# A two-layer kernel: loads and v's first gathers re-queued on the sync engine, gelu moved ahead of the first scores, condition groups one chunk later, identity tables on ScalarE

**Trace summary.** How to read it: one execution, slowest core, us unless ns; L and a number is a source line. 1 busy time by engine, 2 the same in 40 slices (tenths; PEclk the granted TensorE clock), 3 DMA queues, 4 the chain that set the end, 5 groups by cost and what they waited for, 6 DMA issues and landing times.

```text
span 467.6 us, 13150 instructions
## 1 busy us (share of the span) xinstructions
PE 396.0 (85%) x4294; PEld 311.1 (67%) x4294; DVE 325.0 (70%) x1548; ACT 242.7 (52%) x1200; POOL 194.2 (42%) x498
## 2 busy tenths in 40 slices
PE   4769987989689997999899899999999999888652
PEld 3557766766344456787788788788788788676432
DVE  4476888585222457677787888888888888785664
ACT  2433433433315565556666666666666666543343
POOL 3335667577400344523633623623633632633000
PEclk9578999899989997555555555555555555555555
DMA  7411111011100000000000000000000000000000
GB/s 208 98 15 20 19 24 22 14 25 25 17 0 1 0 2 2 1 1 2 2 1 3 1 2 15 2 3 11 0 0 11 0 0 13 4 1 11 2 0 34
DMA packets 26997, 7.16 MB, mean 15 GB/s; under 512 B 21208, under 2 KB 26272, under 8 KB 26944
## 3 DMA queue, kind: packets, MB, share of 16 engines
q1 hardware_dynamic: 25072, 6.16, 5.9%
q10 hardware_dynamic: 1872, 0.34, 0.4%
HBM read 4.38 MB, written 2.10 MB: 14 GB/s over the span
## 4 chain that ended last, share of the span: by engine, by line
PE 50%; DVE 26%; issue 8%; ACT 7%; DMA 5%; SPq 3%; ACTq 1%; POOL 0%; DVEq 0%
PE psum L687 9%; PE psum L667 6%; PE psum L658 4%; PE psum L677 4%; PE psum L601 3%; SPq L222 3%; DMA v_dram<-kv 3%; DVE rh_hi L1371 2%; ACT g_r L942 2%; DVE hg_lo L1416 2%; DVE hg_hi L1412 2%; PE psum L695 2%; DVE rh_lo L1375 2%; PE psum L668 2%; PE psum L705 2%
## 5 line engine op out<-in xcount | busy, mean ns | idle before, releaser
L381 POOL TENSOR_TENSOR fac_a<-root,inv_a 128x64 f32<-128x64 f32 x16 | 5.1, 321 | 139.2 <-DVE inv_a L1316 139.2
L664 PE MATMUL psum<-hg_hi,w_lo 128*128 128x16 f16 x254 | 47.4, 191 | 7.8 <-DVE hg_hi L1412 7.1
L942 ACT ACTIVATE g_r<-psum 128x16 f32<-128x16 f32 x128 | 23.6, 185 | 57.8 <-PE psum L668 57.1
L321 POOL TENSOR_TENSOR kbd<-kv,kmask 128x1024 f32<-128x1024 f32 x16 | 32.8, 2049 | 43.8 <-issue 15.1
L962 ACT ACTIVATE add<-psum 128x16 f32<-128x16 f32 x128 | 23.7, 185 | 44.6 <-PE psum L668 41.8
L664 PEld LDWEIGHTS psum<-hg_hi,w_lo 128*128 128x128 f16 x254 | 33.0, 130 | 20.4 <-DVE hg_hi L1412 18.8
L667 PE MATMUL psum<-hg_lo,w_lo 128*128 128x16 f16 x254 | 38.2, 184 | 7.8 <-DVE hg_lo L1416 2.5
L1371 DVE TENSOR_TENSOR rh_hi<-g_r,hg 128x16 f16<-128x16 f32 x127 | 22.8, 180 | 30.0 <-ACT g_r L942 27.9
L665 PE MATMUL psum<-hg_hi,w_hi 128*128 128x16 f16 x254 | 43.1, 174 | 0.0
L951 ACT ACTIVATE h_rnn<-psum,b_rnn 128x16 f32<-128x16 f32 x128 | 35.7, 279 | 12.0 <-PE psum L668 11.9
L1412 DVE TENSOR_TENSOR_SCAN hg_hi<-keep,add 128x32 f16<-128x32 f32 x128 | 29.1, 227 | 17.5 <-ACT add L962 13.7
(11 more groups left out here) (215 smaller groups left out, 1387.6 us busy)
## 6 DMA issues: line engine op xcount, KB each, us to landing
v_c<-v_dram SPq DMA_DIRECT2D x120, 8.0 KB, 1.8
out_t<-x_all SPq DMA_DIRECT2D x8, 128.0 KB, 1.9
v_dram<-kv SPq DMA_DIRECT2D x15, 64.0 KB, 1.6
x_all<-in_x SPq DMA_DIRECT2D x3, 256.0 KB, 4.9
w_ff<-in_w_ff SPq DMA_DIRECT2D x1, 512.0 KB, 7.3
w_rec<-in_w_rec SPq DMA_DIRECT2D x1, 256.0 KB, 6.4
w_qkv<-in_w_qkv SPq DMA_DIRECT2D x1, 192.0 KB, 2.7
x_all<-in_x SPq DMA_DIRECT2D x1, 192.0 KB, 4.2
```

The lines of the kernel that those rows point to most:

```text
L664: pe.matmul(ps, w_lo[:, w, :], hi, start=False, stop=False, skip_group_check=True)
L942: act.activation(g_r[:, :], gate(0, odd)[:, cols], ACT.Sigmoid).then_inc(g_rs, 1)
```

**Timings so far.**

| | before |
|---|---|
| median of 3 runs | 465.76 us (463.39 to 469.06) |
| the profiled execution: time, span | 469.38 us, 467.6 us |
| busy PE / PEld / DVE / ACT / POOL | 396.0 / 311.1 / 325.0 / 242.7 / 194.2 us |
| granted TensorE clock, 0 to 7 us; 7 to 23 us; 23 to 57 us | 1.00; 0.71; 0.89 |
| the same, 57 to 86 us; 86 to 110 us; 180 us to the end | 0.94; 1.00; 0.50 |
| mean busy share of the 16 DMA engines, 0 to 7; 7 to 23; 23 to 57 us | 0.58; 0.60; 0.12 |
| VectorE's sums into x of the feed-forward's first tile, in the chain | 136.43 us |

**Task.**

```python
x = x + L0_attn(L0_cond(cond_1024, x), ...)     # the stage that the diff touches
x = x + L0_ffn(L0_cond2(cond_1024, x, ...), ...)
x = x + L1_attn(L1_cond(x, cond_1024, ...), ...)
x = x + L1_ffn(L1_cond2(x, cond_1024, ...), ...)

def L0_cond(query, values):                     # the "condition": softmax over the batch
    weights = einsum('bd,bsd->bs', query, values) / sqrt(D)
    return values * softmax(weights, axis=0)[..., None]

def L0_attn(query, ...):                        # 16 heads of 8; attention among the 16
    ...                                         # batch members of one time step
    probs = softmax(einsum('sbhd,tbhd->bhst', q, k) * scaling)
    return einsum('bhst,tbhd->sbhd', probs, v) @ out_weight.T

def L0_cond2(cond, x, W, W_proj, b_proj):
    u = gelu(cond @ W_proj + b_proj)            # the "gate gelu"
    return (u @ W[:D])[:, None, :] + einsum('bnd,dc->bnc', x, W[D:])

# L0_ffn: two linear layers, weights rounded to 8 bits and back, plus a low-rank term.
# L1_cond and L1_cond2: recurrences over 128 time steps (tanh; gated).
# L1_attn: a complex linear scan that needs the inverse of a 64 x 64 complex matrix V.
```

**Patch.**

- On the sync engine the start-up queue holds the first loads of x, w_qkv, the masks and w_o; then the wait for v's first write and its eight gathers (before: on ScalarE's queue), then one more load of x. The other 24 loads are issued within the loop, up to three after the gathers of chunks 1 to 9. c2_w and c2_b are issued by ScalarE. Two new semaphores split the wait for w_qkv and for the identity from that for the masks.
- The first matmul and the gelu of the gate (with its function tables) come after the exponential of group 0.
- The groups 2, 3 and 4 of the condition are each made one chunk later; the magnitudes of w_ff, their maxima and the splitting of the biases follow.
- VectorE's three products of the identity by a constant (two_i) become three ScalarE activations in iteration 5.

```diff
...
 NEWTON_COUNTS = (20, 1, 1, 4)
 NEWTONS = sum(NEWTON_COUNTS)
 GROUPS = ((0, 128), (128, 384), (512, 512), (1024, 512), (1536, 512))
-GROUP_AT = {0: 2, 3: 3, 6: 4}
+GROUP_AT = {1: 2, 4: 3, 7: 4}
 RSQRT_MAGIC = float(0x5f3759df)
 RSQRT_STEPS = 3
 QMAX = 127.0
...
         g_s = sb("g_s", [128, 2 * CH])
 
 
-        ld_c, ld_w, ld_u, ld_att, ld_ff, ld_v, ld_rec, ld_l1, ld_b = (
-            sem(n) for n in ("ld_c", "ld_w", "ld_u", "ld_att", "ld_ff", "ld_v", "ld_rec", "ld_l1", "ld_b"))
+        ld_c, ld_w, ld_u, ld_qkv, ld_id, ld_att, ld_ff, ld_v, ld_rec, ld_l1, ld_b = (
+            sem(n) for n in ("ld_c", "ld_w", "ld_u", "ld_qkv", "ld_id", "ld_att", "ld_ff", "ld_v", "ld_rec", "ld_l1", "ld_b"))
         ld_x = [sem("ld_x" + str(g)) for g in range(len(GROUPS))]
         zeros_set, q_setup, h0_set, s_div = (sem(n) for n in ("zeros_set", "q_setup", "h0_set", "s_div"))
         (c_prod, c_sum, c_max, c_sub, c_exp, c_tot, c_rec, c_wts) = (
...
                 at = slice(first, first + n)
                 sp.dma_start(x_all[:, at], d["x"][:, at]).then_inc(ld_x[g], 16)
 
+            def load_last(first):
+
+                loads = ((w_rnn[:, :], "w_rnn"), (w_ax[:, :, :], "w_ax"), (w_out2[:, :], "w_out2"),
+                         (v_ri[:, :, :], "v_ri"), (h0_ri[:, :], "h0_ri"), (w_gx[:, :, :], "w_gx"),
+                         (b_gx[:, :, :], "b_gx"), (b_rnn[:, :], "b_rnn"), (w_q[:, :], "w_q"),
+                         (b_q[:, :], "b_q"), (w_in[:, :], "w_in"), (b_in[:, :], "b_in"),
+                         (w1[:, :], "w1"), (b1[:, :], "b1"), (w2[:, :], "w2"),
+                         (b2[:, :], "b2"), (w_y[:, :], "w_y"), (b_y[:, :], "b_y"))
+                for dst, src in loads[first:first + 3]:
+                    sp.dma_start(dst, d[src]).then_inc(ld_l1, 16)
+
             load_x(0)
-            for dst, src in ((w_qkv[:, :, :], "w_qkv"), (kmask[:, :], "kmask"), (w_o[:, :], "w_o"),
-                             (vmask[:, :], "vmask")):
-                sp.dma_start(dst, d[src]).then_inc(ld_att, 16)
+            sp.dma_start(w_qkv[:, :, :], d["w_qkv"]).then_inc(ld_qkv, 16)
+            sp.dma_start(kmask[:, :], d["kmask"]).then_inc(ld_att, 16)
             load_x(1)
-            for dst, src in ((c2_w[:, :, :], "c2_w"), (c2_b[:, :], "c2_b")):
-                sp.dma_start(dst, d[src]).then_inc(ld_u, 16)
+            sp.dma_start(vmask[:, :], d["vmask"]).then_inc(ld_att, 16)
+            sp.dma_start(w_o[:, :], d["w_o"]).then_inc(ld_att, 16)
             load_x(2)
+            sp.wait_ge(s_vd0, 16)
+            v_blocks(sp, 0, s_vc0)
             load_x(3)
-            load_x(4)
-            sp.dma_start(w_ff[:, :, :], d["w_ff"]).then_inc(ld_w, 16)
-            for dst, src in ((a_ff[:, :], "a_ff"), (b_ff[:, :], "b_ff"), (bias_ff[:, :], "bias_ff")):
-                sp.dma_start(dst, d[src]).then_inc(ld_ff, 16)
-            sp.dma_start(w_rec[:, :, :], d["w_rec"]).then_inc(ld_rec, 16)
-            for dst, src in ((w_rnn[:, :], "w_rnn"), (w_ax[:, :, :], "w_ax"),
-                             (w_out2[:, :], "w_out2"), (v_ri[:, :, :], "v_ri"), (h0_ri[:, :], "h0_ri"),
-                             (w_gx[:, :, :], "w_gx"), (b_gx[:, :, :], "b_gx"), (b_rnn[:, :], "b_rnn"), (w_q[:, :], "w_q"),
-                             (b_q[:, :], "b_q"), (w_in[:, :], "w_in"), (b_in[:, :], "b_in"), (w1[:, :], "w1"),
-                             (b1[:, :], "b1"), (w2[:, :], "w2"), (b2[:, :], "b2"), (w_y[:, :], "w_y"),
-                             (b_y[:, :], "b_y")):
-                sp.dma_start(dst, d[src]).then_inc(ld_l1, 16)
 
             for c in range(1, NCH):
                 par = c % 2
...
                 if c >= 2:
                     sp.wait_ge(s_vbd, c - 1)
                 v_blocks(sp, par, s_vc)
+                if c == 1:
+                    sp.dma_start(w_ff[:, :, :], d["w_ff"]).then_inc(ld_w, 16)
+                if c == 2:
+                    load_x(4)
+                    sp.dma_start(w_rec[:, :, :], d["w_rec"]).then_inc(ld_rec, 16)
+                if c == 3:
+                    for dst, src in ((a_ff[:, :], "a_ff"), (b_ff[:, :], "b_ff"), (bias_ff[:, :], "bias_ff")):
+                        sp.dma_start(dst, d[src]).then_inc(ld_ff, 16)
+                if 4 <= c < 10:
+                    load_last(3 * (c - 4))
 
             sp.wait_ge(split_b, 5)
             for part in range(3):
...
             sp.wait_ge(stored, 16 * (NCH // 2))
 
         LAST = NCH // 2 - 1
-        W_LOADS, U_LOADS, ATT_LOADS, FF_LOADS, V_LOADS, L1_LOADS = 16 * 1, 16 * 2, 16 * 5, 16 * 3, 16 * 2, 16 * 18
+        W_LOADS, U_LOADS, ATT_LOADS, FF_LOADS, V_LOADS, L1_LOADS = 16 * 1, 16 * 2, 16 * 3, 16 * 3, 16 * 2, 16 * 18
 
         @block.gpsimd
         def _(pool):
...
                     v_heads(c, par)
                 if 4 <= c < 6:
                     split_recurrent(c - 4)
-                if 8 <= c < 12:
-                    split_biases(c - 8)
+                if 11 <= c < 15:
+                    split_biases(c - 11)
 
             pool.wait_ge(ld_att, ATT_LOADS)
             k_heads(0, 0)
...
 
             pe.wait_ge(ld_c, 16)
             cond_sum(0)
+            element_logits(0)
             pe.wait_ge(n_fro, 1)
             pe.matmul(bank[7][:, 0:1], ones[:, :], fro[:, 0:1], start=True, stop=True).then_inc(n_sum, 1)
 
...
                 if k == FB - 1:
                     mm.then_inc(f_pr, 1)
 
-            pe.wait_ge(ld_att, ATT_LOADS)
+            pe.wait_ge(ld_qkv, 16)
             qkv(0, 0)
             newton_t(0)
             cond_sum(1)
             newton_x(0)
-            element_logits(0)
             newton_t(1)
             pe.wait_ge(zeros_set, ZEROS)
-            pe.wait_ge(c_sub, 2)
+            pe.wait_ge(ld_id, 16)
+            pe.wait_ge(ld_att, ATT_LOADS)
             run_attention(pe, attention)
 
             def ff_step(t, j):
...
         @block.scalar
         def _(act):
             act.dma_start(cond[:, :], d["cond"]).then_inc(ld_c, 16)
+            act.dma_start(c2_w[:, :, :], d["c2_w"]).then_inc(ld_u, 16)
             for dst, src in ((a_n[:, :], "a_n"), (a_t[:, :], "a_t")):
                 act.dma_start(dst, d[src]).then_inc(ld_v, 16)
-            act.dma_start(ident[:, :], d["ident"]).then_inc(ld_att, 16)
+            act.dma_start(ident[:, :], d["ident"]).then_inc(ld_id, 16)
+            act.dma_start(c2_b[:, :], d["c2_b"]).then_inc(ld_u, 16)
             act.wait_ge(zeros_set, 1)
-            act.activation(exp_warm[:, :], ones[:, 0:1], ACT.Exp)
+            act.activation(exp_warm[:, 0:1], ones[:, 0:1], ACT.Exp)
 
             def element_gelu():
 
+                act.activation(exp_warm[:, 1:2], ones[:, 0:1], ACT.Gelu)
                 act.wait_ge(ld_u, U_LOADS)
                 act.wait_ge(u_1, 1)
                 act.activation(u_c2[:, :], bank[0][:, 0:B], ACT.Gelu, bias=c2_b[:, 0:1]).then_inc(u_g, 1)
-                act.activation(exp_warm[:, :], ones[:, 0:1], ACT.Exp)
+                act.activation(exp_warm[:, 2:3], ones[:, 0:1], ACT.Exp)
 
             def cond_exp(g):
                 first, n = GROUPS[g]
...
                     act.activation(attn_t[:, :], bank[6][:, 128:256], ACT.Copy).then_inc(s_attc, 1)
                 if c in GROUP_AT:
                     cond_exp(GROUP_AT[c])
-                if c == 1:
+                if c == 3:
                     act.wait_ge(ld_w, W_LOADS)
                     act.activation(wabs[:, :, :], w_ff[:, :, :], ACT.Abs).then_inc(w_abs, 1)
+                if c == 5:
+                    newton_tables()
+
+            def newton_tables():
+
+                act.wait_ge(ld_id, 16)
+                for s in range(1, len(NEWTON_SCALES)):
+                    act.activation(two_i[:, s, :], ident[:, :], ACT.Copy, scale=2 * NEWTON_SCALES[s]).then_inc(n_tab, 1)
 
             cond_exp(0)
+            element_gelu()
             act.wait_ge(zeros_set, ZEROS)
             kv_parts(0, 0)
             act.wait_ge(s_v, 1)
...
             q_parts(0, 0)
             newton_ev(0)
             cond_exp(1)
-            element_gelu()
-            act.wait_ge(s_vd0, 16)
-            v_blocks(act, 0, s_vc0)
 
             def ff_gelu(t, k):
                 act.wait_ge(f_fc, FB * t + k + 1)
...
                 s = sum(n >= sum(NEWTON_COUNTS[:i]) for i in range(1, len(NEWTON_COUNTS)))
                 dve.wait_ge(n_t, n + 1)
                 if s:
-                    dve.wait_ge(q_setup, len(NEWTON_SCALES))
+                    dve.wait_ge(n_tab, len(NEWTON_SCALES) - 1)
                 dve.scalar_tensor_tensor(dd[:, :], bank[7][:, 0:128], -NEWTON_SCALES[s],
                                          two_i[:, s, :], ALU.mult, ALU.add).then_inc(n_d, 1)
 
-            def newton_tables(part):
-
-                for s in range(1, len(NEWTON_SCALES)) if part else (0,):
-                    dve.tensor_scalar(two_i[:, s, :], ident[:, :], 2 * NEWTON_SCALES[s], None,
-                                      ALU.mult).then_inc(q_setup, 1)
```

(24 more changed lines are left out.)

**After the run.** The edit cost 1.2% of the run time.

The changed kernel takes 471.56 us (median of 6 executions, 469.49 to 473.35) against 466.66 us for the kernel before (median of 6, 463.39 to 469.06). The ratio is 1.0115, with a 95% interval of 1.0087 to 1.0143: 4.9 us slower.

A forecast was written before the change was run, and what follows sets the result against it. It took the attention as bound by the TensorE, VectorE and ScalarE round up to chunk 9, then the sync queue. A gain of 8 us less 3 us gave 5 us, from 465.8 to 460.8 us, range 455.5 to 466.5 us.

The forecast's parts named there:

- The cost of the loads a chunk: Sync loop, chunks 4 to 9: three loads each add 1.4 us a chunk, from 6.3 to some 7.5 us.
- Gain at chunk 9: about 8 us: Attention up to chunk 9: about 4.5 us from ScalarE's gelu, tables and gathers, 3.5 us from VectorE's identity tables.
- the subtraction of 3 us: Sync loop at chunk 10: with the loads it falls about 3 us behind the engines, kept to the attention's end.
- The start: ScalarE, 12.27 to 18.77 us: gelu, tables and gather issues leave the path; about 4.5 of 6.5 us count.
- The identity tables: VectorE's three tables, 3.81 us in the chain, go to ScalarE: 3.5 us gained.
- The other rivals: From the experiments: clock drops to 0.50 some 4 us earlier; or regrouped condition and gelu slow the engines' round.
- The way in which I said the time could come out slower: Sync loop: 11 us of added issues less 3.6 us idle, start gives only 4 us; ends near 469 us.
- slower by over 1%: Whole kernel: the outcome of a time over 1% slower than before, chance 0.11.

**Why the prediction was wrong.**

I predicted 460.8 us, range 455.5 to 466.5 us; the kernel takes 471.6 us, 4.9 us slower than before instead of 5 us faster.

**The main cause.** The sync engine's loop writes each chunk's v to DRAM, waits for it, and issues eight gathers. The change put 24 loads into this loop. With the 18 last of them issued at the start instead, and nothing else altered, the kernel took 466.45 us against 471.56 us: 5.1 us, all of the 4.9 us by which the change lost. With the same 18 put into the loop of the kernel before it took 469.48 us against 466.99 us (ratio 1.0051, 0.9995 to 1.0107), and chunk 10's v was written at 89.28 us instead of 83.11 or 86.60 us.

**The cost of the loads a chunk** was nearly right. I said about 7.5 us a chunk from chunk 4 on; it was 7.65 us (44.15 to 90.05 us for six), where the kernel before took 6.65 and 6.87 us. The trace shows the issues one by one, 0.43 us each at a distance of 0.47 us.

**The step that failed** is "Gain at chunk 9: about 8 us", and the subtraction of 3 us from it. I let the engines run ahead by 8 us first and then charged the loop only from chunk 4 on, as if it started there 8 us earlier too. The engines did run ahead: chunk 4's v was finished at 35.85 us, 8.5 and 6.8 us earlier than in the two profiles of before. But a gain of the engines reaches the end only through the loop, and in the changed kernel the loop was already the limit in chunks 1 to 4: the chain of waits lies in the sync queue and its transfers from 17.10 to 64.20 us, and chunk 4's v lay ready for 8.3 us before it was written, at 44.15 us, where the two profiles of before have 45.39 and 43.18 us. From there the 18 loads set the distance, and chunk 10's write came at 90.05 us, 3.5 and 6.9 us later than before. Worked out from the first profile, a gain of 5 us at chunk 10 would have put that write near 81.6 us (86.60 less 5), and at 7.5 us a chunk chunk 4's near 36.6 us: of the 8.4 us between 81.6 and 90.05 us, 7.5 us were there at chunk 4 and 0.9 us came from the 7.65 us a chunk. The engines in turn had to wait for the loop, and by chunk 9 their lead was 2.3 and 0.3 us (v finished at 74.63 us; 76.91 and 74.92 us before).

The terms inside it:

- *The start* was to give 4.5 us. Chunk 1's v was written at 17.10 us instead of 19.82 or 20.44 us, so 2.7 to 3.3 us; chunk 2's v was finished at 22.53 us instead of 27.38 or 27.18 us, so 4.7 to 4.9 us. The size came out, but in part by luck: TensorE now takes the gate's first matmul before the first projection, and that waits for c2_b, the last of six loads on ScalarE's queue, which landed at 7.39 us, so the first projection began at 8.44 us instead of 7.04 us; and TensorE's granted clock from 15 to 23 us was 1.00 instead of 0.50 and 0.71. I had priced neither.
- *The early loads*, in chunks 1 to 3, I had left out of the sum. Chunk 2's gathers waited 3.81 us for the write that stood behind the 512 KB of w_ff, and 1.56 us once w_ff was issued at the start; the issues themselves are 2.8 us more (six at 0.47 us). "DMA: Bandwidth & Descriptors" of the Trainium skill, under "Two DMAs through the same engine are not ordered", says that descriptors within one queue of one DMA engine start in order, though they are pipelined; by that a small write behind a large load starts after it, and the trace agrees, with 3.81 against 1.56 us. With these six loads alone at the start the kernel took 469.92 us, 1.6 us less than the changed one; the other 18 still bound it by chunk 10, and its engines had lost their lead (chunk 4's v finished at 42.43 us), so this is no price of the six alone. How the 8.3 us at chunk 4 divide between these loads and the loop's own round trips was not isolated.
- *The identity tables* were to give 3.5 us. Alone in the kernel before, made by ScalarE, they give 3.4 us (462.92 against 466.28 us). The term was right; in the changed kernel it fell where the chain lies in the loop (17.10 to 64.20 us), and it only made v lie ready longer.

**The other rivals.** The granted clock does not explain the loss: it is 1.00 instead of 0.71 from 7 to 23 us (and 0.93 instead of 1.00 from 86 to 110 us), and what follows the attention takes 331.7 us after and 331.2 and 331.4 us before, at most 0.5 us. The way in which I said the time could come out slower, near 469 us with the loads counted in full and a small gain at the start, is close to what happened; to slower by over 1% I gave 0.11. It too put the loss in the added issues and a smaller start, not in a loop that was the limit before chunk 4.

**What stays open.** The start's new order and the condition groups moved one chunk later were not run alone. With all 24 loads at the start and the rest of the change kept the kernel took 464.56 us (0.9991, 0.9936 to 1.0046), not clearly better than before and above the 462.92 us of the tables alone. Its trace shows two places where something may be given back: chunk 1's write at 21.02 us, and 10.3 us from chunk 9's v to chunk 10's. In that stretch group 4's weights now fall in the iteration of the feed-forward weights' scale, but the granted clock differs too: 10.3 us at 0.85, against 9.7 us at 0.82 and 8.2 us at 1.00 in the kernel before, and 10.0 us at 0.83 with the tables alone moved and the groups where they were. At a clock of 1.00 the changed kernel took 9.8 us there, with VectorE busy for 8.1 us instead of 6.5 us, so the moved work may cost something. None of this was isolated.

**What to carry to other kernels.**

A queue that carries a round trip per tile (write, wait, gather) is an engine with a period of its own: add up its issues and transfers per tile and read from its waits how much slack it has before putting a load on it, however small the load. Here the slack over the attention was 14.3 us in 130 us (10.9 us in a second profile), and 24 issues of 0.47 us with the transfers behind them used up all but 1.4 us of it. And price a gain at the point where its stage hands over to the one that sets the end: a saving on the engines is worth nothing in a stretch where the same change makes the queue the limit. The quickest sign is the time between a tile's being finished and its being written: 1.0 us for chunk 4 before, 8.3 us after.

**What the runs showed of the hardware.**

VectorE's product of a 128x128 float32 tile by a constant took 0.22 us at 8.4 us, with GpSimd idle. Three of them took 3.89 us in iteration 1 of the kernel before, the time in which GpSimd ran two products over 1,024 elements. VectorE and GpSimd there (timeline, 26 to 32 us):

```profile
...
27.49 3.89 DVE L1120 TENSOR_SCALAR two_i<-ident 128x128 f32<-128x128 f32 x3
31.30 0.67 DVE L1101 TENSOR_REDUCE ssum<-wts 128x32 f32<-128x512 f32 x1
```

```profile
...
27.34 1.93 POOL L321 TENSOR_TENSOR kbd<-kv,kmask 128x1024 f32<-128x1024 f32 x1 [3.62 <-issue]
29.35 1.95 POOL L334 TENSOR_TENSOR vbd<-v_c,vmask 128x1024 f32<-128x1024 f32 x1
```

The longest took 1.97 us, and the last ended within 0.1 us of GpSimd's second product. On ScalarE, in the changed kernel, the same three took 0.30 us each:

```profile
L914 ACT ACTIVATE two_i<-ident x3: 299/302/303, 57.3 to 57.7; 128x128 f32<-128x128 f32 x3
```

"GPSIMD Engine Reference" of the Trainium skill, under "Specifications", says that GpSimd shares its SBUF interfaces with VectorE, with contention for VectorE's instructions in a two-port mode or with two SBUF inputs; the trace agrees that the two get in each other's way, with 3.89 us for three against 0.22 us for one. Whether VectorE's product was in such a mode no run here shows.

A write of v of 64 KB takes 1.55 us from issue to landing when nothing is near it, but chunk 3's took 3.48 and 3.00 us in the two profiles of before and 3.15 us with the six early loads at the start, all without a load ahead of it, and 1.58 us with all 24 at the start. Why was not found. And the gathers' issues, 3.62 us for eight, took 4.2 to 5.2 us in about half of the chunks of every kernel.
